# Loading every second image of x through ScalarE's queue in a two-convolution kernel

## The chip, the cores and the metric

The kernel runs on the 8 cores of one Trainium2 chip. The metric is device time in microseconds of the slowest core. The cores exchange nothing: every core reads all of x and computes the first convolution in full, and only 16 of the 128 output channels of the second.

## The reference

```python
def _qconv(x, w):                       # 8-bit symmetric, per tensor: x and w rounded to 127 levels of max|.|
    return conv(quant(x), quant(w), stride 1, padding 1, 3x3)

identity = x                            # (32, 128, 56, 56) f32
out = _qconv(x, w1)                     # 128 -> 128 channels
out = relu(_bn(out, gamma1, beta1))     # mean and variance over images and pixels
out = _qconv(out, w2)
out = _bn(out, gamma2, beta2)
return relu(out + identity)
```

The scale of the first quantization is the maximum of |x| over all 32 images. No pixel can be quantized before all of x has been seen.

## The kernel before

The work has four stages, one after the other.

1. **Range.** All 32 images of x are read from device memory into a ring of 14 slots in on-chip memory (`ring`, one image is 128 partitions x 3136 f32, 1568 KB). VectorE takes the largest absolute value of each image in number order (`find_range`, L634 to L637), and counts it in the semaphore `range_found`. The last three images (29 to 31) come in four pieces each, and VectorE takes these piece by piece (L665 to L674). Only the maximum is kept, so a slot may be written again once its image has been searched: image a goes to slot a % 14, and for a >= 14 its load waits for `range_found >= a - 13` (L305). In the same stage the weights w1 and w2 are loaded through ScalarE's queue, their ranges are found, and they are scaled and rounded.
2. **First convolution** with its statistics. The last 14 images are still in the ring, the other 18 are read again. PE, VectorE, GpSimd and ScalarE share the work; sums are spilled to `y1_spill`.
3. **Second convolution** of the normalized sums, for the core's own 16 channels.
4. **Output**: second normalization, residual and relu.

The order around the change is written by hand, one list of instructions for each engine:

- **SP** (L302 to L314) issues the loads of x in number order, images 0 to 12 without a wait. Slot 13 is first used for `w_raw`, the weights, so image 13 waits for `w_ready >= 3` (L307), which VectorE gives when the last rounded weights are written (L631).
- **ScalarE** (L516 to L521) issues six transfers at the start: `w_raw`, `pars`, `ident`, `sign_rows`, `w2_raw`, `w_own`. Then it waits for a rate from VectorE (L522), scales `w_raw` (L524), waits for the second rate and scales `w_own` (L527). Nothing more is on its list until the quantizing of stage 2.
- **VectorE** finds the range of w1 and the signs (L612 to L627), then images 0 and 1 (`EARLY = 2`, L640 to L642), then does the weight work (L643 to L662: products of the taps, the range of w2, rounding of w2), then images 2 to 28 (L663), then the twelve pieces. After that the maximum goes through PE to all partitions (L677), and `rate_ready` (L680) starts stage 2.

The wait of a load for its own slot and VectorE's order are given by these lines alone:

```python
for a in range(B):                                   # SP, L302
    if a >= SLOTS: sp.wait_ge(range_found, a - SLOTS + 1)
    elif j == SLOTS - 1: sp.wait_ge(w_ready, 1 + BH)
...
for a in range(EARLY): find_range(a)                 # VectorE, L641; then the weight work
for a in range(EARLY, B - TAILS): find_range(a)      # L663
```

Of the kernel before, what the change touches and what calls it, by code (L numbers as in the profile page):

```python
# [16 lines left out]
B, H, W = 32, 56, 56  # L17
HW = H * W
# [15 lines left out]
SLOTS = 14  # L34
# [11 lines left out]
BV, BH = 4, 2  # L46
# [3 lines left out]
TAILS, TAIL = 3, 4  # L50
# [8 lines left out]
def image_at(p):  # L59

    return (B - SLOTS + p) % B


def slot_b(p):
    return (B - SLOTS + p) % SLOTS
# [43 lines left out]
def build_program(nc):  # L109
# [14 lines left out]
    x_d = x.rearrange("b c h w -> c b (h w)")  # L124
    y1_d = nc.dram_tensor("y1_spill", (P, B - SLOTS, HW), F32, kind="Internal").ap()

    with ExitStack() as ctx:
        def sb(name, shape, dt):
            return ctx.enter_context(nc.sbuf_tensor(name, shape, dt))

        def sem(name):
            return ctx.enter_context(nc.semaphore(name))

        ring = sb("ring", [P, SLOTS + 1, HW], F32)
# [68 lines left out]
        x_loaded = [sem(f"x_loaded{j}") for j in range(SLOTS + 1)]  # L203
        tail_loaded = [[sem(f"tail{m}_loaded{k}") for k in range(TAIL - 1)] for m in range(TAILS)]
# [8 lines left out]
        range_found = sem("range_found")  # L213
# [6 lines left out]
        w_ready = sem("w_ready")  # L220
# [75 lines left out]
            return p * CH + c + 1  # L296


        @block.sync
        def _(sp):  # L300

            for a in range(B):  # L302
                j = a % SLOTS
                if a >= SLOTS:
                    sp.wait_ge(range_found, a - SLOTS + 1)  # L305
                elif j == SLOTS - 1:
                    sp.wait_ge(w_ready, 1 + BH)  # L307
                if a < B - TAILS:
                    sp.dma_start(ring[:, j, :], x_d[:, a, :]).then_inc(x_loaded[j], 16)
                else:  # L310
                    for k in range(TAIL):
                        part = slice(k * HW // TAIL, (k + 1) * HW // TAIL)
                        done = x_loaded[j] if k == TAIL - 1 else tail_loaded[a - B + TAILS][k]
                        sp.dma_start(ring[:, j, part], x_d[:, a, part]).then_inc(done, 16)  # L314

            def next_x(p):
                j = slot_b(p)
                sp.wait_ge(stored[j], (p // SLOTS + 1) * 16)
                sp.wait_ge(aggregated, p + 1)
                sp.dma_start(ring[:, j, :], x_d[:, image_at(p + SLOTS), :]).then_inc(x_loaded[j], 16)  # L320

            for p in range(B - SLOTS):
                sp.wait_ge(combined, (p + 1) * CH)
                sp.dma_start(y1_d[:, p, :], ring[:, slot_b(p), :]).then_inc(stored[slot_b(p)], 16)
                if p > 0:
                    next_x(p - 1)
            next_x(B - SLOTS - 1)
            sp.wait_ge(shared_done, B * CH)
            sp.dma_start(ident, diagonal).then_inc(ident_loaded, 16)
            sp.dma_start(same_place, same_channel).then_inc(par_loaded[2], 16)  # L330
            sp.wait_ge(own_done, B * CH)
            sp.dma_start(x_early, x_own[:, 0:XE * N2]).then_inc(early_loaded, 16)
            sp.wait_ge(combined, B * CH)
            sp.dma_start(ring[:, SLOTS, 0:KEPT], y1_d[:, place_at(SLOTS), 0:KEPT]).then_inc(x_loaded[SLOTS], 16)
            sp.wait_ge(aggregated, B)
            sp.dma_start(ring[:, SLOTS, KEPT:HW], y1_d[:, place_at(SLOTS), KEPT:HW]).then_inc(x_loaded[SLOTS], 16)

            for r in range(SLOTS + 1, B):
                j = SLOT_C[r]
                if r == SLOTS + 1:  # L340
                    sp.wait_ge(odd_rows_read, AFTER_C[r] + 1)
                    sp.dma_start(ring[:, j, HW // 2:HW], y1_d[:, place_at(r), HW // 2:HW]).then_inc(x_loaded[j], 16)
                    sp.wait_ge(even_rows_read, AFTER_C[r] + 1)
                    sp.dma_start(ring[:, j, 0:HW // 2], y1_d[:, place_at(r), 0:HW // 2]).then_inc(x_loaded[j], 16)
                    continue
                sp.wait_ge(even_rows_read, AFTER_C[r] + 1)
                sp.wait_ge(odd_rows_read, AFTER_C[r] + 1)
                sp.dma_start(ring[:, j, :], y1_d[:, place_at(r), :]).then_inc(x_loaded[j], 16)
            for k in range(YPARTS):
                sp.wait_ge(even_rows_read, X_AFTER[k] + 1)  # L350
                sp.wait_ge(odd_rows_read, X_AFTER[k] + 1)
                lo = XE * N2 if k == 0 else 0
                sp.dma_start(ring[:, X_SLOT[k], lo:HW], x_own[:, k * HW + lo:(k + 1) * HW]).then_inc(own_loaded[k], 16)

            for n, (k, lo, images) in enumerate(PIECES_D):
                sp.wait_ge(relu_done, n + 1)
                at = k * HW + lo * N2
                sp.dma_start(out[:, at:at + images * N2], piece_x(PIECES_D[n])).then_inc(out_stored, 16)
            sp.wait_ge(out_stored, len(PIECES_D) * 16)
# [154 lines left out]
        @block.scalar  # L514
        def _(act):
            act.dma_start(w_raw, w1).then_inc(w_loaded[0], 16)  # L516
            act.dma_start(pars[:], par).then_inc(par_loaded[0], 16)
            act.dma_start(ident, diagonal).then_inc(ident_loaded, 16)
            act.dma_start(sign_rows, gamma1_rows).then_inc(par_loaded[1], 16)
            act.dma_start(w2_raw, w2.rearrange("p t o -> p (t o)")).then_inc(w_loaded[1], 16)  # L520
            act.dma_start(w_own, w2_own).then_inc(w_loaded[2], 16)  # L521
            act.wait_ge(w_rate, 1)  # L522
            nc.scalar.activation(v("sink"), v("magic"), ACT.Sqrt)
            nc.scalar.activation(w_raw, w_raw, ACT.Identity, bias=v("magic"), scale=w_steps[:, 0:1]).then_inc(w_scaled, 1)  # L524
            act.wait_ge(w_loaded[2], 16)
            act.wait_ge(w_rate, 2)
            nc.scalar.activation(w_own, w_own, ACT.Identity, bias=v("magic"),  # L527
                                 scale=w_steps[:, 1:2]).then_inc(w_scaled, 1)

            def quantize(p, h):  # L530
                lo, hi = HALVES[h]
                if h == 0 and p >= SLOTS:
                    act.wait_ge(x_loaded[slot_b(p)], 16 * loads_b(p))
                if h == 0 and p >= 2:
                    act.wait_ge(own_done, (p - 1) * CH)
                nc.scalar.activation(pixels(p, lo, hi), pixels_in(p, lo, hi), ACT.Identity,  # L536
                                     bias=v("raised"), scale=v("x_steps")).then_inc(q_ready, 1)

            act.wait_ge(cleared, 2)
            act.wait_ge(rate_ready, 1)  # L540
            quantize(1, 0)
            for p in range(B):
                for c in range(CH):
                    g = p * CH + c
                    act.wait_ge(shared_done, g + 1)
                    if g >= 2:
                        act.wait_ge(combined, g - 1)
                    parts = 4 if (p, c) in NESTED else 3
                    nc.scalar.copy(shared[:, g % 2, 2:2 + parts], shared_psum[:, g % 2, 0:parts]).then_inc(shared_out, 1)  # L549
                    if p == 0 and c == 0:  # L550
                        quantize(1, 1)
                    elif p > 0 and c < 2 and p + 1 < B:
                        quantize(p + 1, c)
            act.wait_ge(var_ready, 1)
            nc.scalar.activation(v("root"), v("var_eps"), ACT.Sqrt).then_inc(rooted, 1)

            act.wait_ge(rate_ready, 2)
            for r in range(B):
                if r >= SLOTS:
                    act.wait_ge(x_loaded[SLOT_C[r]], 16 * LOADS_C[r])  # L560
                if r >= 2:
                    act.wait_ge(y2_done, r - 1)
                nc.scalar.activation(z_rows_of(r, 0), sums_of(r, 0), ACT.Relu,  # L563
                                     bias=v("z_bias"), scale=v("z_scale")).then_inc(even_rows_read, 1)
            act.wait_ge(var_ready, 2)
            nc.scalar.activation(v("root"), v("var_eps"), ACT.Sqrt).then_inc(rooted, 1)

            act.wait_ge(rate_ready, 3)
            for n, piece in enumerate(PIECES_D):
                act.wait_ge(sum_done, n + 1)  # L570
                here = piece_x(piece)
                nc.scalar.activation(here, here, ACT.Relu, bias=v("shift2")).then_inc(relu_done, 1)  # L572
# [305 lines left out]
```

## Time and profile before

| what | value |
|---|---|
| median of 3 runs | 607.03 us (606.3 to 607.57) |
| profiled execution | 606.95 us, span 605.2 us (core 0) |
| spans of the 8 cores | 599.8 to 605.2 us |
| VectorE busy in the span | 513.2 us (85%) |
| PE busy in the span | 391.9 us (65%) |
| DMA, SP's queue (q1) | 151.08 MB, 74.6% of 16 engines |
| DMA, ScalarE's queue (q10) | 1.39 MB, 0.8% |
| first stage, core 0 | search of the last piece ends at 164.07 us |

The profiled execution is 1.75 us longer than the span of its slowest core. The share of the 16 DMA engines and the GB/s are read in the slices of the page; the busy shares of the engines are averages over stages that have different limits, and in the first 164 us PE does almost nothing. Landing times of one transfer are its start plus the time to landing that the table of issues gives.

### The profile page before, as it was taken

Reading aid. Unit: us, or ns where it says so; the run is one execution under the profiler, and the core shown is the slowest. Engines: PE = TensorE matmul, PEld = TensorE weight load, DVE = VectorE, ACT = ScalarE, POOL = GpSimd, SP = SyncE. Lnnn points to the kernel's source line nnn. Section 1 sums busy time; section 2 is a strip of 40 time slices with the busy share of each in tenths; the row PEclk is TensorE's granted clock in tenths of the full one; section 3 lists DMA queues with packets and bytes.
Section 4 is the critical chain, followed back from the end, with each engine's and each line's share of the span. In section 5 each row is a group of like instructions: output and inputs, shape, how many; then the busy total and the mean of one; then the engine's idle time right before and its main releaser. Section 6 shows DMA issues by size and latency. Waiting matters only on the chain.

```text
span 605.2 us, 10609 instructions; the slowest of 8 cores (599.8 to 605.2 us)
## 1 busy us (share of the span) xinstructions
PE 391.9 (65%) x4240; PEld 297.2 (49%) x4240; DVE 513.2 (85%) x843; ACT 265.9 (44%) x246; POOL 286.8 (47%) x265
## 2 busy tenths in 40 slices
PE   0000000000499999999999999999999398888610
PEld 0000000000068777887778877788777265556300
DVE  1199998777879999999999999999999967767384
ACT  0000000000047566575665756657564266667355
POOL 4000000000069999999999999999999200000000
PEclk9999999999999999999999999999999789999865
DMA  9999999999505999999999992000000489999998
GB/s 262 329 342 345 341 342 345 342 332 332 176 1 184 305 319 327 328 328 332 341 313 308 331 309 116 1 2 1 1 2 2 155 281 328 340 344 337 340 359 297
DMA packets 18480, 153.13 MB, mean 253 GB/s; under 512 B 2176, under 2 KB 3456, under 8 KB 7552
## 3 DMA queue, kind: packets, MB, share of 16 engines
q1 hardware_dynamic: 17568, 151.08, 74.6%
q10 hardware_dynamic: 864, 1.39, 0.8%
q8 instruction: 33, 0.54, 0.4%
q14 instruction: 15, 0.12, 0.1%
HBM read 117.14 MB, written 35.32 MB: 252 GB/s over the span
## 4 chain that ended last, share of the span: by engine, by line
DVE 50%; DMA 22%; issue 12%; PE 8%; ACT 3%; SPq 2%; POOL 1%; another core or an unknown queue 0%; ACTq 0%; DVEq 0%; POOLq 0%
DVE ring L723 16%; DVE ring L716 15%; DMA ring<-x 12%; PE psum L503 8%; DMA ring<-y_spill 6%; DVE ring L636 6%; DVE u L692 6%; DMA ring<-gamma_rows 4%; ACT ring L572 2%; SPq L314 2%; DVE triples L735 1%; ACT q L563 1%; DVE ring L673 1%; POOL ring L390 1%; DVE tops L716 1%
## 5 line engine op out<-in xcount | busy, mean ns | idle before, releaser
L390 POOL TENSOR_TENSOR ring<-ring 128x392 f32<-128x392 f32 (+1 forms) x128 | 189.0, 1476 | 25.3 <-ACT ring L549 16.3
L536 ACT ACTIVATE q<-ring,numbers 128x1680 uint16<-128x1680 f32 (+1 forms) x62 | 105.5, 1702 | 120.8 <-DVE numbers L680 120.8
L480 PE MATMUL psum<-q,w_t 128*128 128x196 f16 x1520 | 155.0, 250 | 0.0
L549 ACT COPY ring<-psum 128x588 f32<-128x588 f32 (+1 forms) x128 | 92.9, 726 | 116.8 <-PE psum L468 68.7
L371 POOL TENSOR_TENSOR ring<-q 128x420 f16<-128x420 f16 (+1 forms) x65 | 59.8, 920 | 161.8 <-DVE q L703 161.8
L480 PEld LDWEIGHTS psum<-q,w_t 128*128 128x128 f16 x1520 | 134.2, 96 | 0.1
L723 DVE BATCH_NORM_STATS2 ring<-ring 128x6 f32<-128x392 f32 x256 | 131.3, 552 | 0.1
L716 DVE CUSTOM_DVE_ANT_0 ring<-psum,ring 128x784 f32<-128x784 f32 x128 | 122.4, 956 | 4.3 <-POOL ring L390 2.4
L636 DVE TENSOR_REDUCE ring<-ring 128x1 f32<-128x3136 f32 x29 | 97.8, 3413 | 14.7 <-DMA ring<-x 14.7
L503 PE MATMUL psum<-q,w_t 128*32 128x392 f16 x1536 | 77.0, 354 | 18.7 <-issue 10.5
L433 PE MATMUL psum<-u,w_t 128*128 128x392 f16 x256 | 87.0, 340 | 2.2 <-DVE u L692 2.2
L422 PE MATMUL psum<-w_t 128*128 128x392 f16 x14 | 5.8, 519 | 114.1 <-DVE ring L673 113.6
L433 PE MATMUL psum<-q,w_t 128*128 128x392 f16 x264 | 79.2, 341 | 0.0
L563 ACT ACTIVATE q<-ring,numbers 128x1568 uint16<-128x1568 f32 x32 | 57.9, 1812 | 36.7 <-PE psum L503 24.7
L503 PEld LDWEIGHTS psum<-q,w_t 128*32 128x32 f16 x1536 | 52.3, 99 | 43.3 <-issue 27.4
L692 DVE TENSOR_TENSOR u<-q 128x812 f16<-128x812 f16 (+1 forms) x65 | 63.7, 979 | 0.1
L422 PEld LDWEIGHTS psum<-w_t 128*128 128x128 f16 x14 | 0.9, 108 | 118.6 <-issue 112.5
L812 DVE TENSOR_SCALAR q<-ring,numbers 128x1568 uint16<-128x1568 f32 x32 | 35.1, 1100 | 27.9 <-PE psum L503 18.2
L431 PE MATMUL psum<-q,w_t 128*128 128x392 f16 x132 | 45.0, 341 | 0.0
L431 PE MATMUL psum<-u,w_t 128*128 128x392 f16 x128 | 43.5, 340 | 0.0
L462 PE MATMUL psum<-ring,w_t 128*128 128x196 f16 x256 | 42.5, 247 | 0.0
L379 POOL TENSOR_TENSOR ring<-q 128x224 f16<-128x224 f16 x62 | 35.9, 579 | 0.0
(93 smaller groups left out, 271.0 us busy)
## 6 DMA issues: line engine op xcount, KB each, us to landing
ring<-x SPq DMA_DIRECT2D x47, 1568.0 KB, 30.6
y_spill<-ring SPq DMA_DIRECT2D x18, 1568.0 KB, 13.8
ring<-y_spill SPq DMA_DIRECT2D x16, 1568.0 KB, 24.1
out<-ring SPq DMA_DIRECT2D x14, 392.0 KB, 5.2
ring<-x SPq DMA_DIRECT2D x12, 392.0 KB, 25.1
ring<-x_own SPq DMA_DIRECT2D x3, 1568.0 KB, 40.6
ring<-y_spill SPq DMA_DIRECT2D x2, 784.0 KB, 8.3
ring<-y_spill SPq DMA_DIRECT2D x1, 1498.0 KB, 7.1
```

Source lines behind the costliest of these rows:

```text
L390: nc.gpsimd.tensor_tensor(here[:, 0:2 * rows].rearrange("p (r k) n -> p r k n", k=2), here[:, 2:4].rearrange("p (r k) n -> p r k n", r=1). ...
L431: return pe.matmul(out, weights, crossed, start=start, stop=stop)
L433: return pe.matmul(out, weights, both, start=start, stop=stop)
L480: mm = pe.matmul(bank, w1_t[:, ODD_ROW * row + 5 * k + weight, :], rows(c, row + 2 * k)[:, :, AT_COL[at_col]:AT_COL[at_col] + W2], start=( ...
L503: mm = pe.matmul(psum[32 * row:32 * row + 32, r % Y2_BANKS, 0:N2], w2_t[:, ky, dx, :, :].rearrange("p k o -> p (k o)"), q[:, r % 2, first: ...
L536: nc.scalar.activation(pixels(p, lo, hi), pixels_in(p, lo, hi), ACT.Identity, bias=v("raised"), scale=v("x_steps")).then_inc(q_ready, 1)
L549: nc.scalar.copy(shared[:, g % 2, 2:2 + parts], shared_psum[:, g % 2, 0:parts]).then_inc(shared_out, 1)
L563: nc.scalar.activation(z_rows_of(r, 0), sums_of(r, 0), ACT.Relu, bias=v("z_bias"), scale=v("z_scale")).then_inc(even_rows_read, 1)
L636: nc.vector.tensor_reduce(x_max[:, a:a + 1], ring[:, a % SLOTS, :], AX.X, ALU.max, apply_absolute_value=True).then_inc(range_found, 1)
L692: nc.vector.tensor_tensor(u[:, h, lo:hi, :], q[:, p % 2, first + 2 * lo:first + 2 * hi - 1:2, :], q[:, p % 2, first + 1 + 2 * lo:first + 2 ...
L716: nc.vector.tensor_tensor_reduce(y1_chunk(g), own_psum[:, g % 2], shared[:, g % 2, 0:4], 1.0, LOWEST, ALU.add, ALU.max, tops[:, g:g + 1]). ...
L723: op = nc.vector.bn_stats(stats[:, p % 2, 2 * c + e, :], y1_chunk(g)[:, 2 * e:2 * e + 2, :])
```

## The change

The loads of even images stay on SP, in number order and with the same waits. Those of odd images are issued by ScalarE. Images 1, 3, 5, 7, 9 and 11 come directly behind its six weight and parameter transfers, ahead of its first wait. Image 13 and those after it come behind the scaling of `w_own`, each with the wait that it had on SP, and ahead of the quantizing. Which slot an image goes to, which semaphore it counts, and VectorE's order are as before. A helper, `pieces_of(a)`, gives the parts of an image and their semaphores: one, or four for the last three images.

```diff
         @block.sync
         def _(sp):
 
-            for a in range(B):
-                j = a % SLOTS
+            for a in range(0, B, 2):
                 if a >= SLOTS:
                     sp.wait_ge(range_found, a - SLOTS + 1)
-                elif j == SLOTS - 1:
-                    sp.wait_ge(w_ready, 1 + BH)
-                if a < B - TAILS:
-                    sp.dma_start(ring[:, j, :], x_d[:, a, :]).then_inc(x_loaded[j], 16)
-                else:
-                    for k in range(TAIL):
-                        part = slice(k * HW // TAIL, (k + 1) * HW // TAIL)
-                        done = x_loaded[j] if k == TAIL - 1 else tail_loaded[a - B + TAILS][k]
-                        sp.dma_start(ring[:, j, part], x_d[:, a, part]).then_inc(done, 16)
+                for part, done in pieces_of(a):
+                    sp.dma_start(ring[:, a % SLOTS, part], x_d[:, a, part]).then_inc(done, 16)
...
             act.dma_start(w_own, w2_own).then_inc(w_loaded[2], 16)
+            for a in range(1, SLOTS - 1, 2):
+                act.dma_start(ring[:, a, :], x_d[:, a, :]).then_inc(x_loaded[a], 16)
             act.wait_ge(w_rate, 1)
...
             nc.scalar.activation(w_own, w_own, ACT.Identity, bias=v("magic"),
                                  scale=w_steps[:, 1:2]).then_inc(w_scaled, 1)
+
+            for a in range(SLOTS - 1, B, 2):
+                if a >= SLOTS:
+                    act.wait_ge(range_found, a - SLOTS + 1)
+                else:
+                    act.wait_ge(w_ready, 1 + BH)
+                for part, done in pieces_of(a):
+                    act.dma_start(ring[:, a % SLOTS, part], x_d[:, a, part]).then_inc(done, 16)
```

On ScalarE, from the start of the program to its first quantizing, before (`ring<-w` are the raw weights, `u<-diagonal` is `ident`):

```order
L516 DMA ring<-w 128x1152
L517 DMA pars<-par 128x4
L518 DMA u<-diagonal 128x128
L519 DMA ring<-gamma_rows 128x128
L520 DMA ring<-w 128x1152
L521 DMA ring<-w_own 128x144
L523 ACT_TABLE_LOAD
L523 ACTIVATE numbers<-numbers 128x1 [waits w_rate]
L524 ACTIVATE ring<-ring,numbers,w_steps 128x1152
L527 ACTIVATE ring<-ring,numbers,w_steps 128x144 [waits w_rate,w_loaded2]
L536 ACTIVATE q<-ring,numbers 128x60x28 [waits rate_ready,cleared]
```

The same place on ScalarE with the change, from the last weight transfer on:

```order
L522 DMA ring<-w_own 128x144
L524 DMA ring<-x 128x3136 x6
L526 ACT_TABLE_LOAD
L526 ACTIVATE numbers<-numbers 128x1 [waits w_rate]
L527 ACTIVATE ring<-ring,numbers,w_steps 128x1152
L530 ACTIVATE ring<-ring,numbers,w_steps 128x144 [waits w_rate,w_loaded2]
L539 DMA ring<-x 128x3136 [waits w_ready]
L539 DMA ring<-x 128x3136 [waits range_found] x7
L539 DMA ring<-x 128x784 [waits range_found]
L539 DMA ring<-x 128x784 x3
L539 DMA ring<-x 128x784 [waits range_found]
L539 DMA ring<-x 128x784 x3
```

Six image loads stand between the sixth parameter transfer and the table load, and ten more images between the scaling of `w_own` and the quantizing.

On SP, from the start of the program to the first spill of stage 2, before:

```order
L309 DMA ring<-x 128x3136 x13
L309 DMA ring<-x 128x3136 [waits w_ready]
L309 DMA ring<-x 128x3136 [waits range_found] x15
L314 DMA ring<-x 128x784 [waits range_found]
L314 DMA ring<-x 128x784 x3
L314 DMA ring<-x 128x784 [waits range_found]
L314 DMA ring<-x 128x784 x3
L314 DMA ring<-x 128x784 [waits range_found]
L314 DMA ring<-x 128x784 x3
L324 DMA y_spill<-ring 128x3136 [waits combined] x2
```

and with the change:

```order
L315 DMA ring<-x 128x3136 x7
L315 DMA ring<-x 128x3136 [waits range_found] x8
L315 DMA ring<-x 128x784 [waits range_found]
L315 DMA ring<-x 128x784 x3
L325 DMA y_spill<-ring 128x3136 [waits combined] x2
```

Seven images are left ahead of SP's first wait, and the wait for `w_ready` is gone from its list.

## Rows read from the trace of the kernel before

**Rows 1.** The chain that ended last, first 170 us, shares by line:

```profile
by line: DMA ring<-x 41.6%; DVE ring L636 21.7%; DMA ring<-gamma_rows 15.1%; SPq L314 5.8%; DVE ring L673 2.8%; DVE q L703 1.6%; another core or an unknown queue 1.2%; PE psum L412 1.0%; issue 0.8%; DVE ring L644 0.8%; DVE w_part L602 0.7%;
```

**Rows 2.** Windows, core 0; last three columns: PE clock, DMA share, GB/s:

```profile
1.80:38.90 37.10, 0.77 (x2) 0.50 (x2) 12.53 (x17) 2.73 (x3) 4.98 (x3) 1.00 0.99 320
38.90:134.20 95.30, 0.80 (x2) 0.50 (x2) 82.87 (x44) 0.51 (x1) 0.00 (x0) 1.00 1.00 341
```

**Rows 3.** Waits to 165 us: total us, times, longest:

```profile
DVE ring L636 <- DMA ring<-x: 14.7, 12, 1.7
```

**Rows 4.** VectorE's timeline, core 0: start, us, line, operation, idle before:

```profile
29.54 6.73 DVE L636 TENSOR_REDUCE ring<-ring 128x1 f32<-128x3136 f32 x2
36.19 1.35 DVE L644 SCALAR_TENSOR_TENSOR ring<-ring 128x1152 f32<-128x1152 f32 x1
...
46.10 49.98 DVE L636 TENSOR_REDUCE ring<-ring 128x1 f32<-128x3136 f32 x15
96.40 3.42 DVE L636 TENSOR_REDUCE ring<-ring 128x1 f32<-128x3136 f32 x1 [0.33 <-DMA ring<-x]
...
105.99 3.42 DVE L636 TENSOR_REDUCE ring<-ring 128x1 f32<-128x3136 f32 x1 [1.06 <-DMA ring<-x]
...
115.50 3.42 DVE L636 TENSOR_REDUCE ring<-ring 128x1 f32<-128x3136 f32 x1 [1.52 <-DMA ring<-x]
...
124.44 3.42 DVE L636 TENSOR_REDUCE ring<-ring 128x1 f32<-128x3136 f32 x1 [0.79 <-DMA ring<-x]
...
134.22 3.42 DVE L636 TENSOR_REDUCE ring<-ring 128x1 f32<-128x3136 f32 x1 [1.19 <-DMA ring<-x]
139.08 3.42 DVE L636 TENSOR_REDUCE ring<-ring 128x1 f32<-128x3136 f32 x1 [1.45 <-DMA ring<-x]
...
159.23 4.84 DVE L673 TENSOR_REDUCE ring<-ring 128x1 f32<-128x784 f32 x5 [1.12 <-DMA ring<-x]
```

**Rows 5.** DMA queues from 10 to 20 us; ScalarE's issues, KB, us to landing:

```profile
q1 hardware_dynamic: 273, 3.09, 98.0%
q10 hardware_dynamic: 273, 0.08, 4.1%
...
ring<-w_own ACTq DMA_DIRECT2D x1, 72.0 KB, 35.7
u<-diagonal ACTq DMA_DIRECT2D x1, 64.0 KB, 20.8
pars<-par ACTq DMA_DIRECT2D x1, 2.0 KB, 15.4
```

**Rows 6.** SP's image loads issued at 1.17, 3.21, 4.21, 5.29; issue timeline:

```profile
ring<-x SPq DMA_DIRECT2D x1, 1568.0 KB, 15.2
ring<-x SPq DMA_DIRECT2D x1, 1568.0 KB, 35.6
ring<-x SPq DMA_DIRECT2D x1, 1568.0 KB, 44.2
ring<-x SPq DMA_DIRECT2D x1, 1568.0 KB, 52.9
...
0.74 103.17 SPq L309 DMA_DIRECT2D ring<-x  x29
...
5.29 6.80 SPq L309 DMA_DIRECT2D ring<-x  x1
```

**Rows 7.** VectorE's timeline on core 3, landing 26 and the pieces:

```profile
135.96 3.42 DVE L636 TENSOR_REDUCE ring<-ring 128x1 f32<-128x3136 f32 x1 [1.37 <-DMA ring<-x]
...
153.15 11.15 DVE L673 TENSOR_REDUCE ring<-ring 128x1 f32<-128x784 f32 x12
```

**Rows 8.** ScalarE's timeline, core 0, first stage:

```profile
1.18 0.45 ACTq L517 DMA_DIRECT2D pars<-par  x1
1.66 0.45 ACTq L518 DMA_DIRECT2D u<-diagonal  x1
...
3.35 0.49 ACTq L521 DMA_DIRECT2D ring<-w_own  x1
3.87 1.28 ACT L523 ACT_TABLE_LOAD   x1 [3.87 <-issue]
29.66 0.20 ACT L523 ACTIVATE numbers<-numbers 128x1 f32<-128x1 f32 x1 [24.50 <-DVE w_steps L610]
...
45.13 0.51 ACT L527 ACTIVATE ring<-ring,numbers,w_steps 128x144 f32<-128x144 f32 x1 [14.03 <-DVE w_steps L610]
```

**Rows 9.** Cores, us from first to last instruction:

```profile
core 0: 605.2 us, clock 0.965
...
core 3: 604.5 us, clock 0.964
```

More of the change, by code:

```diff
@@ L296, in odd_free, with pieces_of @@
             return p * CH + c + 1
+        def pieces_of(a):
+            j, m = a % SLOTS, a - B + TAILS
+            if m < 0:
+                return [(slice(0, HW), x_loaded[j])]
+            return [(slice(k * HW // TAIL, (k + 1) * HW // TAIL), tail_loaded[m][k] if k < TAIL - 1 else x_loaded[j])
+                    for k in range(TAIL)]
         @block.sync
         def _(sp):
-            for a in range(B):
-                j = a % SLOTS
+            for a in range(0, B, 2):
                 if a >= SLOTS:
                     sp.wait_ge(range_found, a - SLOTS + 1)
-                elif j == SLOTS - 1:
-                    sp.wait_ge(w_ready, 1 + BH)
-                if a < B - TAILS:
-                    sp.dma_start(ring[:, j, :], x_d[:, a, :]).then_inc(x_loaded[j], 16)
-                else:
-                    for k in range(TAIL):
-                        part = slice(k * HW // TAIL, (k + 1) * HW // TAIL)
-                        done = x_loaded[j] if k == TAIL - 1 else tail_loaded[a - B + TAILS][k]
-                        sp.dma_start(ring[:, j, part], x_d[:, a, part]).then_inc(done, 16)
+                for part, done in pieces_of(a):
+                    sp.dma_start(ring[:, a % SLOTS, part], x_d[:, a, part]).then_inc(done, 16)
             def next_x(p):
```

## The prediction

> **What bounds the kernel now.** I first read the page's slices and the chain up to the start of the convolution. The chain gives 41.6% of the first 170 us to transfers of x and 21.7% to VectorE's range search [rows 1]. Then the windows: from 38.9 to 134.2 us the DMA engines are busy all the time, at 341 GB/s, with VectorE busy 82.87 of 95.3 us [rows 2]. So the first stage runs at the pace of the loads. In the waits VectorE stands 14.7 us in 12 waits for x [rows 3]; that idle time is all the slack it has over the loads. Its timeline shows the order [rows 4]: images 0 and 1 from 29.54, then the weight work from 36.19 to 46.10, then images 2 to 16 without a pause, and from 96.40 each image starts as it lands. The last piece starts when it lands and ends at 164.07 (159.23 + 4.84). Everything behind that waits for the maximum of x, so what is lost here is lost from the total.
>
> **What the change does.** It removes nothing and adds no byte. SP keeps 16 images, ScalarE's queue gets the other 16, the first six behind its six weight and parameter transfers. The question is when each odd image lands, since VectorE takes them strictly in number order.
>
> *How the two queues share now.* While both have work they take turns: from 10 to 20 us the page of queues counts 273 packets of SP's queue and 273 of ScalarE's, though the latter carry 0.08 MB against 3.09 [rows 5]. `pars`, 2 KB, issued at 1.18, needed 15.4 us; `w_own`, ScalarE's sixth, issued at 3.35, needed 35.7 and landed at 39.05; the sixth image, issued at 3.21, needed 35.6 and landed at 38.8 [rows 5, 6]. So each transfer of ScalarE's queue costs a full image of waiting.
> The Trainium skill states this as a rule (DMA: Bandwidth & Descriptors, Queues, rings and completion order): each DMA engine goes round the queues that have work, a packet from each. By that rule the trace agrees, with 273 against 273.
>
> *Image 1.* Until 38.9 us nothing changes for the weights: SP's six first transfers are now images 0, 2, 4, 6, 8, 10 instead of 0 to 5. Then image 12 on SP and image 1 on ScalarE alternate, and both are there when eight images in all have landed. Total bytes per us stay as they are, so the eighth landing keeps its time: 4.21 + 44.2 = 48.4 us [rows 6]. Image 1 was ready by 16.4 (1.18 + 15.2). VectorE now ends image 0 at 32.9 and waits 15.5 us with the weight work queued behind (L641 to L644). Image 1 ends at 48.4 + 3.4 = 51.8, the weight work (46.10 - 36.19 = 9.9) at 61.7 instead of 46.1: 15.6 us late. Behind it are 27 whole images at 49.98 / 15 = 3.33, that is 89.9, and 12 pieces, which core 3 did in a row in 11.15 [rows 4, 7]. 61.7 + 89.9 + 11.15 = 162.8. Without another wait VectorE would just catch up, and the end would stay at 164.1. The slack of 14.7 us is gone, though.
>
> *The odd images behind it.* The turns go on. Image 14 needs the search of image 0 and can be issued at 32.9; it and image 3 land as ninth and tenth, at about 58.2 (5.29 + 52.9). Then SP has nothing: image 16 needs the search of image 2, which ends at 61.7 + 3.3 = 65.0. ScalarE's queue alone brings 5 and 7 (landings 11 and 12). From there SP gets a slot every two images, 6.7 us, and a pair of images takes two landings, 9.5 us (95.3 us for 20 images is 4.77 each), so SP's queue never runs dry again and both alternate: pairs (16, 9), (18, 11), (20, 13), (22, 15), (24, 17), (26, 19), (28, 21). SP is seven images ahead of ScalarE in number. The landings at which they are complete are 14, 16, 18, 20, 22, 24, 26, whose times are the present starts of images 13, 15, ... 25, since then as now the DMA engines are never idle:
> - 13 at landing 18, 96.4; VectorE wants it at 61.7 + 11 x 3.33 = 98.3: no wait.
> - 15 at landing 20, 106.0; wanted at 105.0: 1.0.
> - 17 at landing 22, 115.5; wanted at 106.0 + 6.7 = 112.7: 2.8.
> - 19 at landing 24, 124.4; wanted at 122.2: 2.2.
> - 21 at landing 26, 134.2; wanted at 131.1: 3.1.
> - 23 alternates with the first short piece of image 30, so it costs a landing and a quarter: 139.1 + 1.2 = 140.3; wanted at 140.9: no wait. 25 and 27 likewise.
>
> From image 21 VectorE runs through: 134.2 + 8 x 3.33 (images 21 to 28) + 11.15 = 172.0 [rows 4]. The sum of the waits gives the same: 162.8 + 1.0 + 2.8 + 2.2 + 3.1 = 171.9. Against 164.1 that is **7.9 us later on core 0**. The last bytes land at 163.1 as before; the end is now VectorE's backlog. On core 3 landing 26 is at 135.96 and the search ends at 164.3 [rows 7]: 135.96 + 26.6 + 11.15 = 173.7, 9.4 later.
>
> *Issue.* SP's issue of the tenth image took 6.80 us, with nine transfers before it not landed [rows 6]. ScalarE will have twelve: the last three issues hold it until its first three have landed, the third at 1.66 + 20.8 = 22.5, and with the table load (1.28) it is free at about 24, before it is wanted at 29.66 [rows 5, 8]. Even if it were held to 48, its scaling of `w_raw` (1.33) is wanted only after image 1, at 51.8: free either way. Without that cover each us past 51.8 is a us. The later image issues on ScalarE (13, 15, ...) wait where it did nothing before: it sat idle from 45.6 until the search was over, which is after the last issue. Image 13 can go at 61.7 instead of 46.2 and is hidden by 7, 9 and 11, the last of which lands sixteenth, near 96.4 - 2 x 4.77 = 87. PE and GpSimd only wait in this stage. SP saves issue time (103 us of span for its 29 issues [rows 6]), which bounds nothing: nobody's data came late for it, as the DMA engines were busy throughout.
> The Trainium skill speaks against any gain there (DMA: Bandwidth & Descriptors, Issuing engines are not separate DMA queues): transfers of different issuing engines run on the same 16 engines, and a second issuer saves only sequencer time. By it the change brings nothing, and rows 2 agree, with a DMA share of 1.00 from one queue.
>
> *Rate of two large streams.* Rows 2 have no such stretch. Nearest above: 341 GB/s of one stream. Nearest below: 320 GB/s from 1.8 to 38.9, images beside small packets. At 320 landing 26 would be 38.9 + 95.3 x 341 / 320 = 140.5, the end 6.3 later still. Above, a gain can't be excluded: at 5% more, 129.7, so 4.5 earlier. I take no change, as the nearest row is a full DMA at 341.
>
> *Sum.* Slowest core: core 0 605.2 + 7.9 = 613.1; core 3 604.5 + 9.4 = 613.9 [rows 9]. The profiled execution took 606.95, 1.75 beyond its span, and lies 0.08 below the median 607.03. That is 614.9 to 615.7; I predict 615.3.
>
> **Rivals.**
> - *Order of issue.* Perhaps the engines serve by time of issue, not in turns. Both queues issued in step until 3.8 us, so equal counts and equal landings fit that too [rows 5, 6]. Then image 1, issued at about 3.9, still lands eighth, 48.4, but 3, 5, 7 follow at once and the rest come nearly in number order: the 15.6 us use up the slack, VectorE ends at 162.8 or with the last landing, 164.1. 607.0, no change. Against it: landings one for one with such unequal sizes are what turns make. 0.11.
> - *More bandwidth, faster.* The place is the DMA engines between 39 and 163 us, the price every later landing. The decisive point: landing 26 must come at 134.2 - 7.9 = 126.3, so 95.3 us must shrink to 87.4, 9% more (372 GB/s); past it the searches alone bind, at 47.6 (image 1, 9.5 / 1.09 after 38.9) + 3.4 + 9.9 + 89.9 + 11.15 = 162.0 at best: 2.1 us gained, about 604.9. Against it: a share of 1.00 and 341 GB/s. 0.04.
> - *More loss.* Two streams of large packets at the slower rate of rows 2, 320 GB/s: 615.3 + 6.3 = 621.6, at half of that loss 618.5. Against it: the slower stretch has tiny packets in every second turn, which large ones are not. 0.10.
> - *The change does not split the load:* excluded by the order of instructions, 15 whole images and 4 pieces left on SP.
>
> **Numbers.** Forecast 0.75 (own range 611 to 618.5). Measurement tells 0.2%, 1.2 us. Faster 0.04, same 0.11, slower 0.85. The range 608 to 620 leaves 0.15 of the cases below and 0.05 above.
>
> **What would show it.** Right: range searches of VectorE with one wait of some 15 us before image 1 (30 to 50 us), the weight work ending near 62, no waits until about 104, then waits only before odd images 15 to 21, and eight images with all twelve pieces without a pause up to about 172, with GB/s near zero from 163. ScalarE's sixth transfer still at 39. Wrong: image 1 before 45 us; or waits before even images too; or a GB/s above 350 in the slices up to 155; or the search ending with the last landing, which is the rival of order of issue.

## The result

The changed kernel takes 614.29 us (median of 6 runs) against 606.72 us of the kernel before (6 runs). The ratio is 1.0115, 95% interval 1.0093 to 1.0137: about 7.0 us slower. One of the six runs took 656.25 us, with four cores at a lower clock (0.865 to 0.909 against 0.96); the ratio leaves it out, and the median of the other five is 613.63. The profiled execution took 614.94 us, 8.0 more than that of the kernel before.

Over the eight cores the search for the maximum of x ends at 169.9 us on average (168.9 to 171.7), before at 162.8 (160.7 to 164.3): 7.1 us later. So the whole loss arises in the first stage. The last transfer of x lands at 162.2 on average, before at 161.8.

VectorE's timeline of the changed kernel, core 6 (the slowest), columns as in [rows 4]; L647 searches whole images, L684 the pieces:

```profile
28.86 3.41 DVE L647 TENSOR_REDUCE ring<-ring 128x1 f32<-128x3136 f32 x1
48.10 3.42 DVE L647 TENSOR_REDUCE ring<-ring 128x1 f32<-128x3136 f32 x1 [15.83 <-DMA ring<-x]
...
61.33 49.98 DVE L647 TENSOR_REDUCE ring<-ring 128x1 f32<-128x3136 f32 x15
112.65 6.74 DVE L647 TENSOR_REDUCE ring<-ring 128x1 f32<-128x3136 f32 x2 [1.33 <-DMA ring<-x]
123.03 6.75 DVE L647 TENSOR_REDUCE ring<-ring 128x1 f32<-128x3136 f32 x2 [3.64 <-DMA ring<-x]
132.63 6.75 DVE L647 TENSOR_REDUCE ring<-ring 128x1 f32<-128x3136 f32 x2 [2.85 <-DMA ring<-x]
141.10 20.05 DVE L647 TENSOR_REDUCE ring<-ring 128x1 f32<-128x3136 f32 x6 [1.72 <-DMA ring<-x]
161.07 10.60 DVE L684 TENSOR_REDUCE ring<-ring 128x1 f32<-128x784 f32 x12
```

Read it against [rows 4]. There VectorE waited briefly before every image from 17 on. Here it waits 15.83 us before image 1, then runs fifteen images, and then waits before 17, 19, 21 and 23 only, always before an odd one and two images apart: the even one behind it is there already. From 141.10 to 171.67 it never waits. Windows of core 6, columns as in [rows 2]:

```profile
38.90:134.20 95.30, 0.80 (x2) 0.50 (x2) 76.54 (x45) 0.51 (x1) 0.00 (x0) 1.00 1.00 337
134.20:163.30 29.10, 0.00 (x0) 0.00 (x0) 27.38 (x11) 0.00 (x0) 0.00 (x0) 1.00 0.89 300
163.30:171.70 8.40, 5.80 (x14) 0.92 (x14) 8.37 (x10) 0.00 (x0) 0.00 (x0) 1.00 0.00 0
```

The transfers keep the DMA engines full up to 134.2 us, and the share of 0.89 behind that is no worse than the 0.85 that the kernel before has from 134.2 to 163.1. For the last 8.4 us nothing moves at all: VectorE works off what has long landed. The DMA engines bound the stage before; in the changed kernel VectorE's backlog of late searches does.

The queues from 70 to 100 us, packets, MB and share, then the median time to landing, core 6:

```profile
q10 hardware_dynamic: 448, 4.96, 50.5%
q1 hardware_dynamic: 450, 5.04, 49.0%
...
ring<-x SPq DMA_DIRECT2D x5, 1568.0 KB, 24.0
ring<-x ACTq DMA_DIRECT2D x4, 1568.0 KB, 51.7
```

The two queues have equal shares, and ScalarE's is the one with the long line. SP runs ahead of it in image numbers.

### The profile page after: what moved, and what is told of

Its sections match the earlier page's. It is cut to its first block, busy times and chain, and to the rows that moved or that the text cites. A ratio compares the mean times of both kernels' runs of the same rounds, so it can differ in the third digit from the quotient of the medians.

```text
span 613.1 us, 10609 instructions; the slowest of 8 cores (606.9 to 613.1 us)
## 1 busy us (share of the span) xinstructions
PE 389.6 (64%) x4240; PEld 296.8 (48%) x4240; DVE 511.9 (83%) x843; ACT 265.9 (43%) x246; POOL 286.8 (47%) x265
## 4 chain that ended last, share of the span: by engine, by line
DVE 52%; DMA 21%; issue 12%; PE 8%; ACT 3%; POOL 1%; another core or an unknown queue 1%; ACTq 0%; DVEq 0%; POOLq 0%
DVE ring L734 16%; DMA ring<-x 15%; DVE ring L727 15%; DVE ring L647 8%; PE psum L504 7%; DMA ring<-y_spill 6%; DVE u L703 6%; ACT ring L583 2%; DVE ring L684 2%; DVE triples L746 1%; ACT q L574 1%; POOL ring L391 1%; DVE tops L727 1%; DVE q L714 0%
## 5 line engine op out<-in xcount | busy, mean ns | idle before, releaser
L481 PEld LDWEIGHTS psum<-q,w_t 128*128 128x128 f16 x1520 | 134.2, 96 | 0.1
L647 DVE TENSOR_REDUCE ring<-ring 128x1 f32<-128x3136 f32 x29 | 97.1, 3411 | 25.4 <-DMA ring<-x 25.4
L504 PE MATMUL psum<-q,w_t 128*32 128x392 f16 x1536 | 74.8, 347 | 18.9 <-issue 12.3
L413 PE MATMUL psum<-u 128*128 128x128 f32 x8 | 3.1, 494 | 65.4 <-DVE u L606 65.4
```

What stands on the lines that cost most here:

```text
L481: mm = pe.matmul(bank, w1_t[:, ODD_ROW * row + 5 * k + weight, :], rows(c, row + 2 * k)[:, :, AT_COL[at_col]:AT_COL[at_col] + W2], start=( ...
L504: mm = pe.matmul(psum[32 * row:32 * row + 32, r % Y2_BANKS, 0:N2], w2_t[:, ky, dx, :, :].rearrange("p k o -> p (k o)"), q[:, r % 2, first: ...
L647: nc.vector.tensor_reduce(x_max[:, a:a + 1], ring[:, a % SLOTS, :], AX.X, ALU.max, apply_absolute_value=True).then_inc(range_found, 1)
```

## The experiments

Two theories stood at the start. *Lead*: with equal shares, the queue that stands ahead in image numbers when both are full stays ahead, and VectorE, which goes by number, does its work too late. *Stall*: the 15.8 us wait before image 1, with 9.9 us of weight work behind it, used up the 14.7 us of slack [rows 3]. Both explain the timeline. Below, "search end" is the mean over the eight cores of the profiled execution: 162.8 before, 169.9 changed. Ratios are to runs of the kernel before that were made beside each variant. Where an image's landing is given without a core, it is the mean over the eight cores.

### Image 1 moved to SP

```diff
-            for a in range(0, B, 2):                  # SP
+            for a in (0, 1, *range(2, B, 2)):
-            for a in range(1, SLOTS - 1, 2):          # ScalarE
+            for a in range(3, SLOTS - 1, 2):
```

> The changed kernel, but image 1 goes on SP behind image 0; ScalarE's queue starts with image 3. Theory (lead): what sets the end is how far SP's images run ahead of ScalarE's when both queues alternate. Image 1 then lands second, near 17 us, the weight work ends near 46 as in the kernel before, but SP still sends 6 turns alone beside the small transfers and stays 7 or more images ahead, so VectorE waits before each odd image from 5 to 21: search ends within 1 us of the changed kernel's 169.9 (mean over cores), ratio 1.010 to 1.014 to the kernel before. Rival (stall): the 16 us wait before image 1 used up VectorE's slack. Then the search ends at 163 to 165, ratio 1.000 to 1.003.

615.51 us, ratio 1.0138 (1.0123 to 1.0154), search end 171.7. Core 0:

```profile
28.61 6.74 DVE L647 TENSOR_REDUCE ring<-ring 128x1 f32<-128x3136 f32 x2
45.16 10.06 DVE L647 TENSOR_REDUCE ring<-ring 128x1 f32<-128x3136 f32 x3
57.86 6.75 DVE L647 TENSOR_REDUCE ring<-ring 128x1 f32<-128x3136 f32 x2 [2.64 <-DMA ring<-x]
67.67 6.75 DVE L647 TENSOR_REDUCE ring<-ring 128x1 f32<-128x3136 f32 x2 [3.06 <-DMA ring<-x]
...
124.99 6.75 DVE L647 TENSOR_REDUCE ring<-ring 128x1 f32<-128x3136 f32 x2 [3.38 <-DMA ring<-x]
134.57 26.70 DVE L647 TENSOR_REDUCE ring<-ring 128x1 f32<-128x3136 f32 x8 [2.84 <-DMA ring<-x]
161.19 10.60 DVE L684 TENSOR_REDUCE ring<-ring 128x1 f32<-128x784 f32 x12
```

Image 2 is searched at 45 us as in the kernel before. The stall is gone and nothing is won: nine waits of 2.1 to 3.4 us before odd images, 5 to 21, take its place. The stall is not what the loss needs. The ratio is as expected, but the search ends 1.8 us after that of the changed kernel, where at most 1 was expected: SP's lead is a full seven images here (28 lands at 134.3 and 21 at 134.5), and in the changed kernel image 21 lands at 131.7.

### The weight work put into the stall

```diff
-            EARLY = 2
+            EARLY = 1
```

> The changed kernel, but VectorE does the weight work after image 0 instead of after image 1 (EARLY = 1), so the 9.9 us of weight work lie in the wait for image 1 and VectorE reaches image 2 some 10 us earlier. Lead theory: slots come free earlier, SP gets its next images before ScalarE's queue has caught up, so the lead grows by about one pair and the end comes later: search ends 2 to 5 us after the changed kernel's, ratio 1.015 to 1.020. Stall rival: 10 us of slack are won back, the search ends with the last landing, 163 to 165, ratio 1.000 to 1.003.

619.25 us, ratio 1.0197 (1.0182 to 1.0212), search end 174.6. The waits for x before whole images, core 0:

```profile
DVE ring L647 <- DMA ring<-x: 27.8, 9, 7.5
```

VectorE reaches image 2 at 52.3 instead of 61.6 and ends 4.7 us later than the changed kernel. Idle time filled with useful work made the kernel slower, since SP's slots come free sooner and its lead grows: image 28 lands at 128.5 instead of 137.1, image 21 at 136.7 instead of 131.7. Only the lead theory gives that sign.

### SP held back, stall kept

```diff
                 if a >= SLOTS:
-                    sp.wait_ge(range_found, a - SLOTS + 1)
+                    sp.wait_ge(range_found, a - 8)
```

> The changed kernel, but from image 14 on SP waits until image a - 7 is searched (range_found >= a - 8), so it can't run ahead, while image 1 still lands at 48 and the 16 us wait with the weight work behind it stays. Lead theory: ScalarE's queue catches up between, waits before odd images vanish, search ends 1 to 3 us after the kernel before (about 164 to 165.5), ratio 1.001 to 1.005. Stall rival: no better than the changed kernel, 169 to 171, ratio 1.010 to 1.014, or worse for the added waits.

609.5 us, ratio 1.0034 (1.0022 to 1.0046), search end 165.3. Core 7, the slowest:

```profile
49.68 3.42 DVE L647 TENSOR_REDUCE ring<-ring 128x1 f32<-128x3136 f32 x1 [16.80 <-DMA ring<-x]
62.92 66.61 DVE L647 TENSOR_REDUCE ring<-ring 128x1 f32<-128x3136 f32 x20
130.00 6.74 DVE L647 TENSOR_REDUCE ring<-ring 128x1 f32<-128x3136 f32 x2 [0.47 <-DMA ring<-x]
139.05 16.73 DVE L647 TENSOR_REDUCE ring<-ring 128x1 f32<-128x3136 f32 x5 [2.31 <-DMA ring<-x]
```

The stall is even a little longer, 16.80. An added wait on SP takes away 4.6 of the 7.1 us. What is left are waits of 0.47 and 2.31 before images 22 and 24, even ones now (all eight cores wait before 24): the added wait holds SP slightly too far back, so that image 24 lands at 137.9 and image 25 at 131.4.

### ScalarE's queue only for the first six odd images

Images 1 to 11 as in the changed kernel, behind the six small transfers; 12 and all later ones on SP in number order.

```diff
-            for a in range(0, B, 2):                                        # SP
+            for a in (*range(0, SLOTS - 1, 2), *range(SLOTS - 1, B)):
+                elif a == SLOTS - 1:
+                    sp.wait_ge(w_ready, 1 + BH)
-            for a in range(SLOTS - 1, B, 2):                                # ScalarE
+            for a in ():
```

> The changed kernel, but only images 1 to 11 go through ScalarE's queue (behind the small transfers, as there); from 12 on all go on SP in number order, 13 behind its wait for the weights. The wait of 16 us before image 1 and the weight work that ends near 61 stay exactly as in the changed kernel. Lead theory: the lead is made up by the time ScalarE's queue is empty, nothing alternates later, the search ends 0 to 1.5 us after the kernel before (162.8), ratio 0.998 to 1.003. Stall rival: at least half of the loss stays, ratio above 1.006.

607.66 us, ratio 0.9998 (0.9988 to 1.0009), search end 163.5. Core 7:

```profile
49.80 3.42 DVE L649 TENSOR_REDUCE ring<-ring 128x1 f32<-128x3136 f32 x1 [16.41 <-DMA ring<-x]
63.04 89.90 DVE L649 TENSOR_REDUCE ring<-ring 128x1 f32<-128x3136 f32 x27
152.85 7.38 DVE L686 TENSOR_REDUCE ring<-ring 128x1 f32<-128x784 f32 x8
160.47 3.88 DVE L686 TENSOR_REDUCE ring<-ring 128x1 f32<-128x784 f32 x4 [0.24 <-DMA ring<-x]
```

This is the sharpest pair with the changed kernel. The full stall costs nothing: VectorE catches up in one run of 27 images and eight pieces, and then waits 0.24 us for the first piece of image 31: it has caught up with the loads. So the loss comes from alternating after image 12; of the 7.1 us, 0.7 are left here in the search end and nothing in the ratio.

### Odd images from 7 on, and the tail

First kernel: images 0 to 5 on SP, then even ones on SP and odd ones on ScalarE. Second kernel: the same, with images 28 to 31 all on SP.

```diff
-            for a in range(0, B, 2):                                        # SP
+            for a in (0, 1, 2, 3, 4, 5, *range(6, B, 2)):                   # first
+            for a in (0, 1, 2, 3, 4, 5, *range(6, B - TAILS - 1, 2), *range(B - TAILS - 1, B)):   # second
-            for a in range(1, SLOTS - 1, 2):                                # ScalarE, both
+            for a in range(7, SLOTS - 1, 2):
-            for a in range(SLOTS - 1, B, 2):                                # ScalarE, second alone
+            for a in range(SLOTS - 1, B - TAILS, 2):
```

> Images 0 to 5 all on SP (they land beside the six small transfers, one turn each), from 6 on even images on SP and odd ones on ScalarE, 7, 9, 11 behind the small transfers. Lead theory: the two queues now stand in step, the landings come nearly in number order, and the search ends 0 to 2 us after that of the kernel before (162.8 mean), ratio 0.999 to 1.004, though ScalarE's queue still carries 13 images. Any theory by which two queues of large transfers cost something in themselves: ratio above 1.006.

609.41 us, ratio 1.0034 (1.0020 to 1.0048), search end 165.4, 2.6 after the kernel before; 0 to 2 was expected. Its core 2, the slowest:

```profile
143.63 10.14 DVE L647 TENSOR_REDUCE ring<-ring 128x1 f32<-128x3136 f32 x3 [3.00 <-DMA ring<-x]
153.69 1.83 DVE L684 TENSOR_REDUCE ring<-ring 128x1 f32<-128x784 f32 x2
155.70 0.97 DVE L684 TENSOR_REDUCE ring<-ring 128x1 f32<-128x784 f32 x1 [0.18 <-DMA ring<-x]
158.38 7.98 DVE L684 TENSOR_REDUCE ring<-ring 128x1 f32<-128x784 f32 x9 [1.70 <-DMA ring<-x]
```

The four pieces of image 29 stand on ScalarE's queue, beside image 28 and then the pieces of image 30 on SP's. Only the first of them alternates with a whole image (28 lands at 150.33 on this core, the piece at 150.51). The other three alternate with pieces of image 30, which are as large: they land at 153.58, 155.68 and 158.35, each just behind one of image 30, at 153.41, 155.51 and 158.18. VectorE wants all of image 29 first. It is complete at 157.4 on average instead of 152.7, and its last piece and the eight behind it follow without a pause.

> The kernel with images 0 to 5 on SP and odd ones from 7 on ScalarE, whose search ended 2.6 us late, but images 28 to 31 all on SP. That kernel alternated image 29's small pieces with whole images of SP. Theory: that alternation made image 29 land 4 us late and is all that was left; here the search ends within 1 us of the kernel before, ratio 0.998 to 1.002. Rival: two queues of large transfers in step still cost something by the skew between the sixteen engines: ratio 1.003 or more as before.

608.32 us, ratio 1.0011 (1.0001 to 1.0021), search end 164.3, image 29 complete at 153.3. By the ratios the tail was two thirds of the loss (0.23 of 0.34%), by the search end 1.1 of 2.6 us. The search ends 1.5 us after that of the kernel before, where at most 1 was expected. Core 0, the slowest:

```profile
144.43 10.07 DVE L647 TENSOR_REDUCE ring<-ring 128x1 f32<-128x3136 f32 x3 [2.93 <-DMA ring<-x]
154.42 10.60 DVE L684 TENSOR_REDUCE ring<-ring 128x1 f32<-128x784 f32 x12
```

Images 26 and 27 land as a pair, at 143.7 and 143.8; in the kernel before 26 landed at 138.4 and 27 at 143.1. All eight cores wait for the pair here (2.0 to 3.5 us) and have no pause after it, so the end is the pair's landing and what is searched behind it: 143.7 + 10.0 + 10.6 = 164.3. Most of the 1.5 us is thus again the order. What two queues may cost in themselves shows as the 0.7 us between 143.1 and 143.8; no run separates that from skew between the DMA engines. So two queues cost almost nothing when they stand in step: ScalarE's queue carries eleven images here.

### One more 2-KB transfer ahead of image 1

```diff
             act.dma_start(w_own, w2_own).then_inc(w_loaded[2], 16)
+            act.dma_start(pars_again[:], par).then_inc(again_loaded, 16)
```

Its tile, its semaphore and ScalarE's wait for it, late in stage 2, are left out here.

> The changed kernel with one transfer more on ScalarE's queue, 2 KB, between w_own and image 1. If the queues take turns packet by packet, it costs image 1 one more image's time: landing at 52 to 53.5 instead of 48.3, VectorE idle some 21 us before it. Lead theory: the longer stall holds SP back too, so its lead shrinks and the search ends 0 to 3 us EARLIER than in the changed kernel (167 to 170), ratio 1.006 to 1.012. Stall rival: the end moves 4 to 5 us later, 174, ratio 1.018 or more. If size sets the cost: image 1 lands within 0.3 us of 48.3 and nothing moves.

612.46 us, ratio 1.0078 (1.0061 to 1.0096), search end 168.5. Its queue, core 6, and the waits of VectorE:

```profile
pars_again<-par ACTq DMA_DIRECT2D x1, 2.0 KB, 40.3
...
DVE ring L651 <- DMA ring<-x: 22.0, 3, 20.9
```

The 2 KB took 40.3 us. Image 1 lands at 53.7 instead of 48.3, 5.3 us for 2 KB (a little more than the 52 to 53.5 expected): the price is a turn, not the bytes. And the kernel is faster than the changed one (1.0078 against 1.0115; the intervals just overlap, the search end is 1.5 us earlier), though VectorE stands 5 us longer: a longer stall holds SP's lead down. Image 28 lands at 142.3 instead of 137.1, image 21 at 127.4 instead of 131.7.

### VectorE searches nearer to the order of landing

```diff
+        SEARCHED = [0, 1, *range(2, 15), 16, 15, 18, 17, 20, 19, 22, 24, 21, 26, 28, 23, 25, 27]
-            for a in range(EARLY, B - TAILS):
+            for a in SEARCHED[EARLY:]:
-                    sp.wait_ge(range_found, a - SLOTS + 1)          # SP, and the same on ScalarE
+                    sp.wait_ge(range_found, searched_before(a - SLOTS))
```

`searched_before` gives an image's place in that list plus one: each load still waits for the search of the image that was in its slot.

> The changed kernel's transfers and queues; only the order in which VectorE searches images 15 to 28 is other: 16, 15, 18, 17, 20, 19, 22, 24, 21, 26, 28, 23, 25, 27, nearer to the order of landing (each load waits for the search of the image that was in its slot). Lead theory: VectorE works on even images while it would wait, so the search ends 3.5 to 6 us earlier than in the changed kernel (about 164.5 to 166.5), bounded then by image 27's landing near 150 with image 27 and twelve pieces behind it, ratio 1.003 to 1.007. Any theory by which the loss lies in the transfers themselves: unchanged, 1.010 or more.

610.48 us, ratio 1.0048 (1.0031 to 1.0065), search end 166.8. The queues and their contents are the changed kernel's (images 16, 21 and 28 land within 0.4 us of where they did there), and 3.1 of 7.1 us are back in the search end, a little under the 3.5 expected; by the ratios it is 4.1 of 7.0. That part lies in the mismatch of two orders and not in the transfers. The rest is mostly still order: all eight cores wait before image 27 (0.7 to 3.0 us), which lands at 151.8.

### The lead and the end, side by side

Means over the eight cores of the profiled executions, us. In the last kernel VectorE's order is another one.

| kernel | 21 lands | 28 lands | search ends |
|---|---|---|---|
| before | 114.9 | 147.7 | 162.8 |
| first six odd images on ScalarE | 115.6 | 148.2 | 163.5 |
| odd from 7 on, last four on SP | 115.4 | 148.5 | 164.3 |
| SP held back | 112.3 | 150.2 | 165.3 |
| odd from 7 on | 115.3 | 149.7 | 165.4 |
| one more 2-KB transfer | 127.4 | 142.3 | 168.5 |
| changed | 131.7 | 137.1 | 169.9 |
| image 1 on SP | 134.5 | 134.3 | 171.7 |
| weight work in the stall | 136.7 | 128.5 | 174.6 |
| changed, nearer to landing | 132.0 | 137.5 | 166.8 |

Among the kernels that search by number, the four with the late image 21 are the four slow ones, in the order of its landing. The stall before image 1 is 0, 16, 0, 16, 0, 21, 16, 0 and 7 us in the first nine rows, and does not follow the end.

No variant beats the kernel before: all of them have the same last landing, near 162 to 163, and in the kernel before the search ends 1.0 us after it already.

## Why the prediction came out right

Predicted 615.3, measured 614.29; +8.3 forecast, +7.0 measured by the ratio. The mechanism was the forecast one. That the total is so near has some luck in it. The sum was made for cores 0 and 3, 7.9 and 9.4 us later; in the profiled execution these two ended 4.8 and 5.9 later, and core 6 ended 9.4 later, near the 172.0 forecast for core 0. Means are the fairer test: landing 26 of the kernel before is at 133.9, so the same sum gives 133.9 + 26.6 + 11.15 = 171.65, and 169.9 was measured. Of these 1.7 us too many, 0.55 are the pieces, and 1.2 come from taking image 21 for the last one waited for. Point by point:

- *Image 1.* Landing forecast 48.4, measured 48.3 on average. Weight work done 61.7, measured 61.6. Wait 15.5, measured 15.8 on core 6 and 15.4 to 16.7 on all.
- *The stall and the odd images.* The prediction said that the stall merely used up the slack (162.8 against 163.1 for the last landing) and that the odd images behind it made the loss. The run with ScalarE's queue for the first six odd images shows both. But its second sum, 162.8 plus the later waits, reads as if the loss needed the stall. It does not: with image 1 on SP there is no stall, and the search ends at 171.7. The first sum, the last late landing and what is searched behind it, is the one that carries over.
- *Which waits, and which one sets the end.* Forecast: before 15, 17, 19, 21, the last decisive. All eight cores had 17, 19, 21, 23, the last decisive; on core 6 that is 141.10 + 20.05 + 10.60. I had given image 23 no wait (140.3 against 140.9), a difference of 0.6 us that was too fine to call.
- *Size of the lead.* This step was mis-sized. I paired 16 with 9, in step, from 65.0 on. Image 16, issued at 64.77 on core 6, needed 14.4 us (below), where landing 14, at 76.8 in the kernel before, gave it 11.8. So 9 landed alone at 74.8 and 16 at 79.7, and SP stood about half an image less ahead: image 21 landed at 131.7 on average, where the prediction had 134.2, and image 28, its supposed twin, at 137.1. The earlier landing of 21 is why the wait before 23 came to set the end: VectorE wanted 23 at 138.4 on average, and it landed at 139.3.
- *The pieces.* Twelve in a row took 10.60 us on every core, not the 11.15 read on core 3 [rows 7].
- *Issue on ScalarE.* Held by a full queue until 20.53, forecast 22.5; needed at 28.98. Free, as said:

```profile
3.94 16.56 ACTq L524 DMA_DIRECT2D ring<-x  x6
20.53 1.28 ACT L526 ACT_TABLE_LOAD   x1 [20.53 <-issue]
28.98 0.20 ACT L526 ACTIVATE numbers<-numbers 128x1 f32<-128x1 f32 x1 [7.17 <-DVE w_steps L621]
```

- *Rate of two large streams.* 337 GB/s on core 6 from 38.9 to 134.2; from 60 to 140 the eight cores have 338 to 341, before 341 to 344. A loss of about 1%; the last landing moved by 0.3 us. The rival "more loss" wanted 320.
- *Rival "order of issue", 0.11.* Refuted in the changed kernel itself. Core 6, ScalarE's load of image 5, issued at 5.07, and SP's of image 14, issued at 32.30:

```profile
ring<-x ACTq DMA_DIRECT2D x1, 1568.0 KB, 57.6
ring<-x SPq DMA_DIRECT2D x1, 1568.0 KB, 25.3
```

Image 14 landed at 57.6, image 5 at 62.7, though it had been issued 27 us earlier. The Trainium skill's rule of packets in turn (DMA: Bandwidth & Descriptors, Queues, rings and completion order) agrees with that, and with 448 packets against 450.
- *Rival "more bandwidth".* No slice of the first stage on the page of the changed kernel is above 345 GB/s, where 372 were wanted.

## What to carry to other kernels

Queues that share the DMA engines take turns by packet, so a consumer that goes by number wants both queues to stand in step: what stands ahead of the second queue's first item, 2 KB or 576 KB alike, costs it a turn and sets a lead that lasts as long as both are full. This stage, which ran at the pace of its transfers, gained nothing from a second issuer (last landing 162.1 against 161.8), and such a stage can lose when the order of landing departs from the order of use. An idle stretch in the trace is not yet a cost: here a 16 us stall was free, and filling it made the kernel slower.

## What the runs showed of the hardware

- A queue that had run dry started late beside a full one. SP's load of image 16, issued at 64.77 on core 6, was followed by 46, 23 and 30 packets of ScalarE's queue and none of SP's in the windows up to 68 us; SP's packets appear in the window from 68 to 70:

```profile
ring<-x SPq DMA_DIRECT2D x1, 1568.0 KB, 14.4
...
q10 hardware_dynamic: 30, 0.38, 108.2%
...
q10 hardware_dynamic: 39, 0.43, 64.9%
q1 hardware_dynamic: 19, 0.24, 38.7%
```

The same happened in four of the variants (SP held back, first six odd images on ScalarE, one more 2-KB transfer, order of landing). In these five kernels, on all eight cores, the first load that SP issued after its queue had emptied had three to five images of ScalarE's queue beside it; its first packet came 3.5 to 4.2 us after the issue, and it landed after 13.9 to 15.5 us. With nothing else under way, SP's first packet came 0.8 to 2.2 us after the issue. What holds it the longer time was not tried.
- The room of a queue does not go by bytes, as far as these cases show. In both queues the tenth transfer is the first whose issue is held, until about when the first of the queue lands. SP's tenth took 6.80 us behind nine images of 1568 KB each [rows 6]. ScalarE's tenth is its fourth image, behind six transfers of 1.39 MB in all and three images; on core 6:

```profile
5.59 5.59 ACTq L524 DMA_DIRECT2D ring<-x  x1
```

With one more 2-KB transfer ahead, the third image is the tenth transfer and is held. Each of these transfers has 128 rows, so no run separates room for transfers from room for rows.
